# A sort that starts its phases backwards, one branch over each unused loop, and a one-hot made by a two-tensor comparison, in a fused vision and graph kernel

## What was changed

Three things change. (1) The first stage of each sort phase no longer works on keys of alternating sign. Before, a phase with two directions took four SCALAR_TENSOR_TENSOR instructions of 1024 elements, and one negation of every other key preceded the sort; now the stage reads its far half backwards and takes two TENSOR_TENSOR of 2048 elements, as the other stages do, and the negation is gone. (2) The late loops were two nested loops with a branch in each turn of the outer one (15 outer turns for the edges on four engines, REST = 12 for the counts on two); now one branch stands over one flat loop. (3) The moving one-hot `hot` compares two bf16 tensors (the code is stored twice and broadcast) in place of a tensor with one float per partition.

```diff
-REST = -(-(COLS // CHUNK - COUNTED) // TURNS)
+REST = COLS // CHUNK - COUNTED
+LATE = -(-(COLS // CHUNK - FIXED) // AHEAD)
...
+        def compared(src, dst, phase, dist_log):
+            vi, vo = (a.rearrange("p (m t d) -> p t m d", t=2, d=2 ** dist_log) for a in (src, dst))
+            far, high = vi[:, 1], vo[:, 1]
+            if dist_log == phase - 1:
+                far, high = far[:, :, ::-1], high[:, :, ::-1]
+            return vi[:, 0], far, vo[:, 0], high
...
-            odd = keys[0][:].rearrange("p (n u) -> p n u", u=2)[:, :, 1]
-            go(dve.tensor_scalar(odd, odd, -1.0, None, ALU.mult))
...
-                if dist_log < phase - 1:
-                    vi, vo = (a[:].rearrange("p (m t d) -> p t m d", t=2, d=d) for a in (src, dst))
-                    for t in range(2):
-                        dve.tensor_tensor(vo[:, t], vi[:, 0], vi[:, 1], ALU.max if t else ALU.min).then_inc(sort_step, 1)
-                else:
-                    us = steps_of[n] // 2
-                    vi, vo = (a[:].rearrange("p (n u t d) -> p u t n d", u=us, t=2, d=d) for a in (src, dst))
-                    for u in range(us):
-                        for t in range(2):
-                            dve.scalar_tensor_tensor(vo[:, u, t], vi[:, u, 1 - u], -1.0, vi[:, u, u], ALU.mult,
-                                                     ALU.max if t else ALU.min).then_inc(sort_step, 1)
+                    dve.wait_ge(sort_step, 2 * n)
+                near, far, low, high = compared(keys[n % 2], keys[(n + 1) % 2], *stages[n])
+                dve.tensor_tensor(low, near, far, ALU.min).then_inc(sort_step, 1)
+                dve.tensor_tensor(high, near, far, ALU.max).then_inc(sort_step, 1)
...
-                go(dve.scalar_tensor_tensor(ehigh[:, s], ekey[:, 2], float(P), ekey[:, 1], ALU.mult, ALU.add))
-                go(dve.tensor_scalar(ehigh[:, s], ehigh[:, s], HIGHS / 2.0, None, ALU.subtract))
+                go(dve.scalar_tensor_tensor(ecode, ekey[:, 2], float(P), ekey[:, 1], ALU.mult, ALU.add))
+                go(dve.tensor_scalar(ehigh[:, s], ecode.unsqueeze(2).broadcast_to([P, CHUNK, 2]), HIGHS / 2.0, None, ALU.subtract))
...
-                    dve.tensor_scalar(hot[:, t % HOT_RING, :], iota512, ehigh[:, s, t:t + 1], None, ALU.is_equal)
+                    dve.tensor_tensor(hot[:, t % HOT_RING, :].rearrange("p (n u) -> p n u", u=2), iota512.rearrange("p (n u) -> p n u", u=2),
+                                      ehigh[:, s, t:t + 1, :].broadcast_to([P, HIGHS // 2, 2]), ALU.is_equal)
```

The loops on TensorE; the edge loop is changed alike on GpSimd, ScalarE and VectorE, the count loop on VectorE:

```diff
-            with pe.Fori(0, TURNS - 1) as outer:
-                with pe.If(outer * (TURNS * CHUNK) + FIXED * CHUNK < plain):
-                    with pe.Fori(0, TURNS // AHEAD) as inner:
-                        turn = outer * (TURNS // AHEAD) + inner
-                        with pe.If(turn * (AHEAD * CHUNK) + FIXED * CHUNK < plain):
-                            for n in range(0, AHEAD * CHUNK, 2):
-                                edge_pair(FIXED * CHUNK + n, turn)
-            with pe.Fori(0, REST) as outer:
-                with pe.If((COUNTED + outer * TURNS) * CHUNK < valid):
-                    with pe.Fori(0, TURNS) as inner:
-                        c = outer * TURNS + inner
-                        with pe.If((COUNTED + c) * CHUNK < valid):
-                            count_chunk(COUNT_GROUP - 1, COUNTED + c, banks[:, 3, 0:NB], False, True)
+            with pe.If(FIXED * CHUNK < plain):
+                with pe.Fori(0, LATE) as turn:
+                    with pe.If(turn * (AHEAD * CHUNK) + FIXED * CHUNK < plain):
+                        for n in range(0, AHEAD * CHUNK, 2):
+                            edge_pair(FIXED * CHUNK + n, turn)
+            with pe.If(COUNTED * CHUNK < valid):
+                with pe.Fori(0, REST) as c:
+                    with pe.If((COUNTED + c) * CHUNK < valid):
+                        count_chunk(COUNT_GROUP - 1, COUNTED + c, banks[:, 3, 0:NB], False, True)
```

More of the change, by code:

```diff
@@ L73 @@
 COUNTED = (IMAGES - 2) * COUNT_CHUNKS
-REST = -(-(COLS // CHUNK - COUNTED) // TURNS)
-assert TURNS * TURNS * CHUNK == COLS and TURNS // AHEAD == IMAGES and FIXED == IMAGES * AHEAD + 1
+REST = COLS // CHUNK - COUNTED
+LATE = -(-(COLS // CHUNK - FIXED) // AHEAD)
+assert TURNS // AHEAD == IMAGES and FIXED == IMAGES * AHEAD + 1
 FFN_AT = CHUNK - 4
@@ L490, in build @@
                    ("split", CHUNK * SPLIT), ("rest", CHUNK * VALS), ("acc", 3 * HALF), ("iota512", HIGHS // 2),
-                   ("iota_low", LOWS // 2), ("ekey", 3 * CHUNK), ("ehigh", AHEAD * CHUNK), ("elow", CHUNK // 2),
+                   ("iota_low", LOWS // 2), ("ekey", 3 * CHUNK), ("ehigh", AHEAD * CHUNK), ("elow", CHUNK // 2), ("ecode", CHUNK),
                    ("one_low", AHEAD * CHUNK * LOWS // 2), ("srcrec", AHEAD * CHUNK * VALS), ("dstrec", AHEAD * CHUNK * GH),
@@ L517, in build @@
         ekey = G["ekey"].bitcast(I32).rearrange("p (s t) -> p s t", s=3)
-        ehigh = G["ehigh"].rearrange("p (s t) -> p s t", s=AHEAD)
+        ehigh = G["ehigh"].bitcast(BF16).rearrange("p (s t u) -> p s t u", s=AHEAD, u=2)
         elow = G["elow"].bitcast(BF16)
+        ecode = G["ecode"]
         one_low = G["one_low"].bitcast(BF16).rearrange("p (s t n) -> p s t n", s=AHEAD, t=CHUNK)
@@ L982, in _ @@
                 fetch(turn * AHEAD + 2, 0)
-            with pool.Fori(0, TURNS - 1) as outer:
-                with pool.If(outer * (TURNS * CHUNK) + FIXED * CHUNK < plain):
-                    with pool.Fori(0, TURNS // AHEAD) as inner:
-                        turn = outer * (TURNS // AHEAD) + inner
-                        with pool.If(turn * (AHEAD * CHUNK) + FIXED * CHUNK < plain):
-                            fetch(turn * AHEAD + FIXED, 1)
-                            fetch(turn * AHEAD + (FIXED + 1), 0)
+            with pool.If(FIXED * CHUNK < plain):
+                with pool.Fori(0, LATE) as turn:
+                    with pool.If(turn * (AHEAD * CHUNK) + FIXED * CHUNK < plain):
+                        fetch(turn * AHEAD + FIXED, 1)
+                        fetch(turn * AHEAD + (FIXED + 1), 0)
         @block.tensor
@@ L1932, in _ @@
                 edge_weights(c + 1)
[L1933 to L1939, removed]
+            with act.If(FIXED * CHUNK < plain):
+                with act.Fori(0, LATE) as turn:
+                    with act.If(turn * (AHEAD * CHUNK) + FIXED * CHUNK < plain):
+                        for n in range(AHEAD):
+                            edge_weights(turn * AHEAD + (FIXED + n))
             act.wait_ge(acc_step, 1)
@@ L2368, in _ @@
                 go(dve.tensor_tensor(src, source, kind, ALU.bitwise_or))
-            odd = keys[0][:].rearrange("p (n u) -> p n u", u=2)[:, :, 1]
-            go(dve.tensor_scalar(odd, odd, -1.0, None, ALU.mult))
             stages = [(phase, dist_log) for phase in range(1, COLS.bit_length()) for dist_log in range(phase - 1, -1, -1)]
             assert len(stages) % 2 == 0 and SORT_HEAD + 2 * BLOCKS == len(stages)
-            steps_of = [4 if dist_log == phase - 1 and 2 ** phase < COLS else 2 for phase, dist_log in stages]
             def sort_stage(n):
-                phase, dist_log = stages[n]
-                d = 2 ** dist_log
-                src, dst = keys[n % 2], keys[(n + 1) % 2]
                 if n:
-                    dve.wait_ge(sort_step, sum(steps_of[:n]))
-                if dist_log < phase - 1:
-                    vi, vo = (a[:].rearrange("p (m t d) -> p t m d", t=2, d=d) for a in (src, dst))
-                    for t in range(2):
-                        dve.tensor_tensor(vo[:, t], vi[:, 0], vi[:, 1], ALU.max if t else ALU.min).then_inc(sort_step, 1)
-                else:
-                    us = steps_of[n] // 2
-                    vi, vo = (a[:].rearrange("p (n u t d) -> p u t n d", u=us, t=2, d=d) for a in (src, dst))
-                    for u in range(us):
-                        for t in range(2):
-                            dve.scalar_tensor_tensor(vo[:, u, t], vi[:, u, 1 - u], -1.0, vi[:, u, u], ALU.mult,
-                                                     ALU.max if t else ALU.min).then_inc(sort_step, 1)
+                    dve.wait_ge(sort_step, 2 * n)
+                near, far, low, high = compared(keys[n % 2], keys[(n + 1) % 2], *stages[n])
+                dve.tensor_tensor(low, near, far, ALU.min).then_inc(sort_step, 1)
+                dve.tensor_tensor(high, near, far, ALU.max).then_inc(sort_step, 1)
             for n in range(SORT_HEAD):
@@ L2410, in count_classes @@
             def count_classes():
-                dve.wait_ge(sort_step, sum(steps_of))
+                dve.wait_ge(sort_step, 2 * len(stages))
                 once(dve.tensor_scalar(keys[1][:], keys[0][:], float_of_bits(CLAMPED_KEY), None, ALU.is_lt, ALU.add,
@@ L2420, in even_stage @@
             def even_stage(n):
-                phase, dist_log = even_stages[n]
-                d = 2 ** dist_log
-                src, dst = even[:, n % 2], even[:, (n + 1) % 2]
```

(25 more changed lines are left out.)

## The program it belongs to

```python
x = x + _L0_conv_ref(_gn(x), ...)              # retention
x = x + _L1_conv_ref(_gn(x), L1_conv_rhs)      # quantised 3x3 convolution
t = t + _L2_attn_ref(_ln_t(t), ...)            # windowed gate
t = t + _L2_ffn_ref(_ln_t(t), ...)             # 16 experts, top 2: h1 = x@w1[e], h2 = x@w2[e], (silu(h1)*h2)@w3[e]
t = t + _L3_attn_ref(_ln_t(t), ...)            # shifted window attention
t = t + _L3_ffn_ref(_ln_t(t), ...)             # graph attention, then 4 experts

# in _L3_ffn_ref: 524288 edges, indices drawn from 0 to 32767
src = jnp.concatenate([edge_index[0], loops])
dst = jnp.concatenate([edge_index[1], loops])
e = leaky_relu(a_src[src] + a_dst[dst])
ee = jnp.exp(e - e_max[dst])
denom = segment_sum(ee, dst)
agg = segment_sum(h[src] * alpha[:, :, None], dst)
```

## The kernel as it stood

| | |
|---|---|
| time, median of 3 | 3618.3 us |
| the profiled execution's own time, and its span | 3621.1 us, 3619.2 us |
| busy: PE, DVE, ACT, POOL | 78%, 68%, 48%, 41% |
| slots of the 16 experts, with the sort's head beside them | about 1539 to 1889 us |
| edge chunks | 2724 to 3439 us |
| late loops | 3439 to 3459 us |
| DVE TENSOR_TENSOR of the sort, 128x2048 | x132, 341.5 us |
| DVE SCALAR_TENSOR_TENSOR of the sort, 128x1024 | x44, 74.2 us |
| DVE TENSOR_SCALAR of the one-hot, 128x512 | x272, 98.0 us |

### One profiled run, no edit

One profiled execution on the slowest core, in us unless ns is written; L12 is line 12 of the kernel. 1 busy time (PEld: TensorE's weight loads), 2 busy tenths in 40 slices (PEclk: granted clock), 3 DMA queues, 4 the chain that ended last, 5 costly groups with the idle time before them and its releaser, 6 DMA issues. The chain is left out here.

```text
span 3619.2 us, 50497 instructions
## 1 busy us (share of the span) xinstructions
PE 2811.1 (78%) x13991; PEld 1286.5 (36%) x14044; DVE 2461.5 (68%) x4155; ACT 1735.6 (48%) x3381; POOL 1467.8 (41%) x1164
## 2 busy tenths in 40 slices
PE   5999899998996566276662488878879999997728
PEld 1222222222221223165551366666633444442212
DVE  4887787777875588799996866666624455444467
ACT  2988787877885566154541344444543222220000
POOL 1221111211200055599997322222037777777400
PEclk9999999998997677599995677777779999998858
DMA  8345245155240121277761011101021111110015
GB/s 264 87 148 161 58 140 161 36 161 145 53 137 24 65 82 71 78 243 211 210 204 37 17 32 32 31 30 23 13 78 43 37 34 41 29 28 5 3 65 214
DMA packets 237360, 319.51 MB, mean 88 GB/s; under 512 B 53356, under 2 KB 173388, under 8 KB 236632
## 3 DMA queue, kind: packets, MB, share of 16 engines
q1 hardware_dynamic: 211544, 296.85, 26.6%
q0 software_dynamic: 25600, 20.17, 3.1%
HBM read 170.16 MB, written 146.75 MB: 88 GB/s over the span
## 5 line engine op out<-in xcount | busy, mean ns | idle before, releaser
L1501 PE MATMUL banks<-arena 128*128 128x512 bf16 x1852 | 434.9, 384 | 54.8 <-DVE arena L2665 51.7
L2144 DVE TENSOR_TENSOR arena<-banks,arena 128x512 f32<-128x512 f32 x512 | 317.8, 683 | 93.1 <-PE banks L1022 73.6
L2144 DVE TENSOR_TENSOR keys<-banks,arena 128x512 f32<-128x512 f32 x512 | 317.9, 684 | 65.8 <-PE banks L1022 44.3
L1692 ACT ACTIVATE arena<-arena 128x512 f32<-128x512 f32 x512 | 288.3, 620 | 137.1 <-DVE arena L2144 88.7
L930 POOL TENSOR_TENSOR arena<-arena 128x256 f32<-128x256 f32 x144 | 342.9, 2416 | 16.5 <-ACT arena L1814 15.2
L2387 DVE TENSOR_TENSOR keys<-keys 128x2048 f32<-128x2048 f32 x132 | 341.5, 2626 | 1.9
L1022 PE MATMUL banks<-arena 96*128 96x512 bf16 x1024 | 292.4, 401 | 50.3 <-DVE arena L2144 38.9
L976 POOL DMA_INDIRECT arena<-dst_dram,edges_now x272 | 279.8, 1029 | 82.9 <-issue 82.0
L976 POOL DMA_INDIRECT arena<-src_dram,edges_now x272 | 278.2, 1023 | 80.4 <-issue 78.8
L1692 ACT ACTIVATE keys<-keys 128x512 f32<-128x512 f32 x512 | 281.1, 618 | 48.5 <-PE banks L1045 38.8
L1501 PEld LDWEIGHTS banks<-arena 128*128 128x128 bf16 x1904 | 184.9, 99 | 314.9 <-issue 69.1
(11 more groups left out here) (421 smaller groups left out, 5649.0 us busy)
## 6 DMA issues: line engine op xcount, KB each, us to landing
sorted_dram<-zeros SPq DMA_DIRECT2D x8, 8192.0 KB, 27.1
arena<-in_w SPq DMA_DIRECT2D x150, 384.0 KB, 4.1
arena<-parts_dram SPq DMA_DIRECT2D x192, 128.0 KB, 4.7
experts_dram<-keys SPq DMA_DIRECT2D x64, 256.0 KB, 2.1
keys<-experts_dram SPq DMA_DIRECT2D x8, 2048.0 KB, 8.5
parts_dram<-nodes SPq DMA_DIRECT2D x16, 768.0 KB, 3.3
slot_out_dram<-zeros SPq DMA_DIRECT2D x8, 1280.0 KB, 29.5
arena<-sorted_dram SPq DMA_DIRECT2D x150, 64.0 KB, 3.3
```

The costliest lines, as they stand in the source:

```text
L1501: pe.matmul(banks[:, bank, :], still[:, at + u, first * LOWS:(first + 8) * LOWS], hot[:, at + u, :], start=False, stop=False, skip_group_c ...
L1692: act.activation(a_slots[r % 2][:, j, :], p_slots[r % 2][:, j, :], ACT.Abs).then_inc(absolute, 1)
L2144: dve.tensor_tensor(p_slots[r % 2][:, j, :], banks[:, j, :], table[:, PER_GROUP * g + j, at:at + HALF], ALU.mult).then_inc(masked, 1)
```

## On the chip

The edit saved 0.58% of the run time.

The kernel after takes 3597.87 us, the median of 6 runs (3589.16 to 3606.04), against 3617.43 us (3616.34 to 3619.41) before: a ratio of 0.9942, 95% interval 0.9925 to 0.9959, or about 21 us less (15 to 27). The medians themselves differ by 19.6 us; gains in us are taken from the ratios here, and where the medians of an experiment say something else they stand beside.

A forecast was written before the change was run, and what follows sets the result against it. GpSimd's products, one per VectorE instruction, were taken to pace the slots, and TensorE's empty loop turns to lie on the path: 3618.3 + 22 (slots) - 18.5 (late loops) = about 3622 us, range 3606 to 3633 us.

The forecast's parts named there:

- The late loops: Loops not entered, where TensorE issues nothing for 20.40 us over 27 outer turns; one branch each gains 18.5 to 19 us.
- the slots: Experts' slots stage, paced by GpSimd's products: 24 us later, some 2 us back from small operations, loss about 22 us.
- The sort: VectorE's sort beside the slots: GpSimd gets one product in per VectorE instruction, all now 2.73 us; slots end 24 us later.
- The forecast rival: Slots: products hang on VectorE's busy time, shorter sort costs nothing, about 3600 us; chance of over 0.2% faster 0.22.
- The one-hot: Beside a stage paced by TensorE or the gathers: about 0.37 against 0.35 us, within 3 us either way.

## Afterwards

### Why the prediction missed

The forecast was about 3622 us, no change to speak of: 22 us lost in the slots, 18.5 us won at the late loops, nothing from the one-hot. Measured were 3597.87 us, about 21 us less than before (15 to 27). The main cause of the miss is the one-hot: put alone into the kernel before, the two-tensor comparison won about 20 us (ratio 0.9944, 0.9924 to 0.9965). By single parts the change gains about 24 us from the loops and 20 us from the one-hot, less about 19 us that the sort's longer instructions cost; that makes 25 us, within the interval of the whole.

- **The late loops, forecast as a gain of 18.5 to 19 us: right.** With the one branch over each flat loop alone, the kernel took 3595.07 us against 3614.5 us, ratio 0.9933 (15 to 33 us less); TensorE's pause between the last edge matmul and the next instruction fell from 20.40 us to 0.2 us (0.7 us in the kernel after). The 27 turns that did nothing stood on the path: before the change ScalarE and VectorE had by then been waiting for the matmul behind TensorE's loops for 59.9 and 34.0 us.
- **The sort, forecast to lengthen the slots by 24 us: right, by its reason too.** The stage of the slots went from 349.6 to 374.2 us. The reason given was that GpSimd gets one product in per VectorE instruction, so that fewer and longer instructions on VectorE make GpSimd slower, though VectorE itself ends sooner. With the first stages of the phases cut into instructions of 1024 elements, same operation and same reversed reading, 131 products again took 318.27 us (319.18 us before), the slots 345.9 us, and the kernel 19 us less than the kernel after. The forecast rival, that only VectorE's busy time counts, is out; that its 3600 us lies near the measured time is coincidence, since it came from a slot stage that keeps its length and a one-hot that gains nothing. The Trainium skill, in "SBUF — State Buffer", § Who interferes with whom, states that a VectorE instruction with two SBUF inputs contends with a GpSimd instruction that reads SBUF, and calls what they share an exclusive lock; here the trace agrees, with one product per 2.73 us beside instructions of that length and one per 1.66 us beside shorter ones.
- **The one-hot, forecast within 3 us either way: this step failed.** It was priced by its own duration, 0.35 against 0.37 us (measured 0.36 and 0.42), beside a stage said to be paced by TensorE or by the gathers, as if the pace of the gathers did not depend on VectorE. The forecast used just this dependence in the slots and left it out here. The trace of before already shows which of the two paces the stage. TensorE is busy for 454.12 of 456 us from 2724 to 3180 us, but GpSimd's 544 gathers form one unbroken row of 723.7 us that waits for TensorE for only 2.4 us in all, and in every trace of this case TensorE's last edge matmul ends 41.5 to 43.0 us after the start of the last gather. The new one-hot lengthened the beat of VectorE's pair (one-hot, then wide product) from 0.83 to 0.905 us. At 0.83 us a held gather plus its pause (1.36 + 0.30 us) is just two pairs, so one held gather is followed by the next; at 0.905 us two gathers fit three pairs (1.17 + 0.30 + 0.94 + 0.30 us) and one of them goes free. The gathers took 558.0 us before and 542.2 us after, and the row shortened by as much.
- **What is shown of that mechanism, and what isn't.** Shown in the trace of the one-hot alone is the shorter row, 709.2 us. That the kind of operation alone does it is excluded: the same two-tensor one-hot in two halves, a pair every 0.97 us, made the row 795.6 us long and the kernel slower by 2.5%. The length of the beat alone doesn't explain it either, for the tensor-scalar one-hot in two halves, at 0.96 us, made a row of 744.2 us. That the beat locks is seen at three lengths: 1.66, 1.73 and 1.92 us from gather to gather for pairs of 0.83, 0.86 and 0.96 us, all with tensor-scalar one-hots. Open is whether a tensor-scalar one-hot with a pair of 0.90 us would win as much: both attempts to get there missed it (0.96 and 0.86 us). So the beat is read from the traces as the cause, and no run sets it apart from the kind of operation.
- **The rest.** Stage by stage the two traces give 19.7 us from the loops and 15.9 us from the gathers, less 24.6 us in the slots: 11 us. The traces differ by more, 3619.2 - 3587.3 = 31.9 us. Of the other 21 us, 6.5 lie before the slots, 6.6 between the slots and the first gather, and 8.8 from the matmul with zeros to the end. No run explains them, and such stages vary between traces: that last one took 159.8 us in the trace of before, 151.1 us in that of after, and 152 to 157 us in the six others.

### What to carry to other kernels

An instruction on VectorE beside a busy GpSimd has two prices: its own time, and where it makes GpSimd wait. Count the instructions, for GpSimd may get one turn per instruction, and compare the period of VectorE's loop with that of GpSimd's: where they divide evenly, GpSimd can be held each time, and a slightly longer VectorE loop can be the faster one. It can also be a much slower one: in this kernel periods of 0.83, 0.905 and 0.97 us gave 723.7, 707.8 and 795.6 us for the same work, so measure it. When an engine looks full in a stage, look also for an unbroken row of dependent work on another that runs across the stage's borders; and put loops that are normally empty behind one branch, or their turns add up to the path at full price.

### What the runs showed of the hardware that was not expected

- Indirect gathers on GpSimd, 0.94 us undisturbed, are held by VectorE's two-tensor bf16 instructions: one that starts inside a product of 0.65 us ends about 0.82 us after it. The Trainium skill, in "SBUF — State Buffer", § Who interferes with whom, holds that a two-tensor instruction does not stall the making of descriptors and marks the reason as inferred; here, with nothing but two-tensor instructions on VectorE beside it, a gather took 6.51 us, so the measurement decides against it for gathers whose indices lie in SBUF. Which part of a gather is held, no run shows.
- Either kind of one-hot holds a gather too. Before the change, one that started at 2911.71 us, inside a tensor-scalar one-hot that ended at 2911.95 us, took 1.06 us and so ended 0.82 us after it; in the kernel after, one that started at 2737.55 us inside a two-tensor one-hot, ended at 2737.84 us, took 1.11 us. And a gather need not start inside the product to be held by it: with the one-hot in two tensor-scalar halves, 66 gathers that began about 0.15 us before it took 1.61 to 1.62 us, while 0.04 us before it, in the kernel after, a gather took its usual 0.94 us.
- A gather can be held over several instructions of VectorE, not just the one that it met: 6.51 us beside pairs of 0.97 us.
- An outer loop turn that only tests a register and goes on cost TensorE 20.40 / 27 = 0.76 us.
